# Causal attention scores from three rounded fp32 products on 49 rows instead of six bf16 products on 97 or 128 rows

### What does this kernel compute?

```python
# x: (2, 2048, 256), 16 heads of 16
x = x + local_attention(layernorm(x))                 # groups of 32 within each head
h = layernorm(layernorm(x)) ; h = causal_conv3(h)     # depthwise, 3 taps
q, k, v = split(h @ attn_w) ; q, k = rope(q), rope(k)
scores = where(causal, q @ k.T / sqrt(16), -1e30)     # T = 2048
y = softmax(scores) @ v
x1 = y0 + y @ proj_w                                  # y0 = the first layernorm
out = x + x1 + moe(layernorm(x1))                     # 4 experts, argmax routing
```

### Which lines change?

In the projection stage q and k are transposed as fp32, rounded to the type float32r by ScalarE, and the rest (value less rounded value) is taken by VectorE; 8 row blocks of fp32 are stored instead of 12 of bf16. In the causal stage a head's stack holds three products (rounded by rounded, rounded by rest, rest by rounded) on 48 rows, and the row of maxima below them; even heads lie from partition 0, odd heads from partition 64. Both the score products and those for the maxima use this stack. A pair's two maxima products go to two neighbouring banks and one reduction takes both. The masks are two products of 64 rows each per head. The order of chunks is 2, 1, 3, 0 with the diagonal steps inside chunk 3, and the lead is 18 steps. Maxima go by four transfers from SBUF to SBUF on the SyncE queue, and the weighing is issued in two halves of the columns. The rows of the expert stage's tokens are padded from 513 to 528 values.

```diff
+PARTS_Q = [0, 0, 1]
+PARTS_K = [0, 1, 0]
+R_BASE = [0, 64]
+R_MAX = 3 * D
-XW = 2 * C + 1
+XW = 2 * C + P // 8
...
-                pool.tensor_tensor(r1[:, n % 2, :], qk[:, n % 2, :], parts[:, n % 4, 0, :], ALU.subtract)
-                pool.tensor_tensor(parts[:, m % 4, 2, :], r1[:, m % 2, :], parts[:, m % 4, 1, :], ALU.subtract)
-                act.activation(parts[:, n % 4, 0, :], qk[:, n % 2, :], ACT.Copy)
-                act.activation(parts[:, n % 4, 1, :], r1[:, n % 2, :], ACT.Copy)
...
-                act.activation(PB[:, k % 2, 6:12, i * P:(i + 1) * P], pP[1], ACT.Copy).then_inc(pba_ready, 1)
+                act.activation(PB[:, k % 2, 0:4, i * P:(i + 1) * P], pP[n % 2], ACT.Copy).then_inc(pba_ready, 1)
...
-                dve.tensor_copy(PB[:, k % 2, 0:6, i * P:(i + 1) * P], pP[0]).then_inc(pbd_ready, 1)
+                dve.wait_ge(pba_ready, n + 1)
+                dve.tensor_tensor(PB[:, k % 2, 4:8, i * P:(i + 1) * P], pP[n % 2],
+                                  PB[:, k % 2, 0:4, i * P:(i + 1) * P].bitcast(FP32), ALU.subtract).then_inc(pbd_ready, 1)
...
-                for k in range(12):
-                    a, f = divmod(k, 4)
-                    last = pe.transpose(pP[k // 6][:, k % 6, :], parts[:, n % 4, a, f * P:(f + 1) * P], IDB[:, :])
+                for f in range(4):
+                    last = pe.transpose(pP[n % 2][:, f, :], qk[:, n % 2, f * P:(f + 1) * P], IDF[:, :])
...
+        LEAD = 18
+        CHUNKS = [2, 1, 3, 0]
+        FULL = 2 * TC
+        STEPS = [(c, kt, max(0, kt - TC * c) * P) for c in CHUNKS
+                 for kt in with_diagonal(list(range(TC * c)), list(range(TC * c, TC * (c + 1))))]
+        TAKEN = [max(n for n in range(2 * NS) if PAIRS[n][0] == c) // 2 - LEAD for c in CHUNKS]
+        MROW = {t + 1: q for q, t in enumerate(TAKEN)}
...
-        stk = sb("stk", [P, NPAR, 2, HG, T], BF16)
+        stk = sb("stk", [P, NPAR, 2, HG // 2, T], FP32R)
-        pM = [PS[:, i, :] for i in range(4)]
+        pM = [PS[:, 2 * i:2 * i + 2, :] for i in range(2)]
...
+                for e in range(HG):
+                    r = R_BASE[e % 2] + R_MAX
+                    sp.dma_start(stk32[r:r + 1, g % NPAR, 0, e // 2, c * QC:(c + 1) * QC],
+                                 nmr[TC * e:TC * (e + 1), n % 2, :]).then_inc(m_loaded, 16)
...
-                pool.dma_start(m_dram[n], nmr[:, n % 2, :]).then_inc(m_stored, 16)
-                for x in range(2):
-                    pool.dma_start(stk[M_ROW[x]:M_ROW[x] + 1, g % NPAR, 0, x::2, c * MC * QC:(c + 1) * MC * QC],
-                                   m[x].unsqueeze(0)).then_inc(m_loaded, 16)
...
-                    dve.reduce_max(mx[:, par, TC * (2 * p + x) + i, k:k + 1], s[:, 0:w], AX.X).then_inc(m_got, 1)
+                dve.reduce_max(mx[:, q % 2, 2 * p:2 * p + 2, i, k], pM[n % 2][:, :, 0:width(c, i, k)], AX.X).then_inc(m_got, 1)
...
-                        pe.matmul(out[x][:, w - P:w], IDB[:, :], MQ[:, 0:P], start=False, stop=True).then_inc(m_put, 1)
+                    for x in range(2):
+                        r = rows_of(x, P // 2)
+                        pe.matmul(out[:, x, w - P:w], HV[r, 0, :], MQ[r, 0, :], start=False, stop=False)
+                    for x in range(2):
+                        r = rows_of(x, P // 2)
+                        last = pe.matmul(out[:, x, w - P // 2:w], HV[r, 1, :], MQ[r, 1, P // 2:P], start=False, stop=True)
...
-                rows = slice(0, ROWS[e % 2])
-                last = pe.matmul(o[:, off:QC], stk[rows, g % NPAR, 1, e, kt * P:(kt + 1) * P],
-                                 stk[rows, g % NPAR, 0, e, c * QC + off:(c + 1) * QC], start=True, stop=kt < TC * c)
-                if kt >= TC * c:
-                    last = pe.matmul(o[:, off:off + P], IDB[:, :], MK[:, 0:P], start=False, stop=True)
+                    rows = rows_of(e % 2, R_MAX + 1)
+                    last = pe.matmul(pS[n % 3][:, off:QC], stk[rows, g % NPAR, 1, e // 2, kt * P:(kt + 1) * P],
+                                     stk[rows, g % NPAR, 0, e // 2, c * QC + off:(c + 1) * QC], start=True, stop=not diagonal)
...
+                if diagonal:
+                    for e in heads:
+                        rows = rows_of(e % 2, P // 2)
+                        pe.matmul(pS[(E * s + e) % 3][:, off:off + P // 2], HV[rows, 0, :], MK[rows, 0, 0:P // 2], start=False, stop=False)
+                    for e in heads:
+                        rows = rows_of(e % 2, P // 2)
+                        pe.matmul(pS[(E * s + e) % 3][:, off:off + P], HV[rows, 1, :], MK[rows, 1, :], start=False, stop=True).then_inc(s_done, 1)
...
+                w = (QC - off) // 2
+                cols = slice(off + half * w, off + (half + 1) * w)
+                    last = pe.matmul(pO[HD * j:HD * j + VW, cols], V[:, NT * b + kt, HG * hg + j, :],
+                                     PR[:, (E * s + j) % NP, cols], start=r in BEGIN, stop=r in LAST and half == 1)
...
+                if now:
+                    score(s, (0, 1))
+                for t in items[:1]:
+                    item(*t)
+                if late:
+                    weigh(s - PVLAG, 0)
+                if now:
+                    score(s, (2, 3))
+                for t in items[1:2]:
+                    item(*t)
+                if late:
+                    weigh(s - PVLAG, 1)
```

More of the change, by code:

```diff
@@ L512, in total @@
                 if n >= 2:
-                    pool.wait_ge(hi_ready, n - 1)
-                    pool.wait_ge(r1_ready, n - 1)
+                    pool.wait_ge(pt_done, n - 1)
                 pool.tensor_tensor(qk[:, n % 2, :], ra[:, n % 2, :], rb[:, n % 2, :], ALU.add).then_inc(qk_ready, 1)
[L517 to L532, removed]
+            for n in range(N):
+                total(n)
         @block.scalar
@@ L781, in attend_phase @@
-        beside = {}
-        def width(c, pair):
-            i, k, p = pair
-            return min(QC, P * (TC * c + i + 1) - QC * k)
[L789 to L810, removed]
-        stk = sb("stk", [P, NPAR, 2, HG, T], BF16)
+        LEAD = 18
+        PVLAG = 2
+        NPAR = 2
+        NY = 4
+        CHUNKS = [2, 1, 3, 0]
+        FULL = 2 * TC
+        def with_diagonal(full, diagonal):
+            return full[:FULL] + diagonal + full[FULL:]
@@ new lines, in attend_causal @@
+        STEPS = [(c, kt, max(0, kt - TC * c) * P) for c in CHUNKS
+                 for kt in with_diagonal(list(range(TC * c)), list(range(TC * c, TC * (c + 1))))]
+        PAIRS = [(c, i, k, p) for c in CHUNKS
+                 for i, k in with_diagonal([(i, k) for i in range(TC) for k in range(c)], [(i, c) for i in reversed(range(TC))])
+                 for p in range(HG // 2)]
+        NS = len(STEPS)
+        assert len(PAIRS) == 2 * NS
+        BEGIN = [min(s for s in range(NS) if STEPS[s][0] == c) for c in CHUNKS]
@@ new lines, in attend_causal, with width, beside @@
+        LAST = [max(s for s in range(NS) if STEPS[s][0] == c) for c in CHUNKS]
+        TAKEN = [max(n for n in range(2 * NS) if PAIRS[n][0] == c) // 2 - LEAD for c in CHUNKS]
+        MROW = {t + 1: q for q, t in enumerate(TAKEN)}
+        RESULT = {s + PVLAG + 3: q for q, s in enumerate(LAST)}
+        def width(c, i, k):
+            return min(QC, P * (TC * c + i + 1) - QC * k)
+        def beside(s):
+            items = []
+            if 0 <= s + LEAD < NS * GG:
+                g, r = divmod(s + LEAD, NS)
+                items += [("scores", g, n) for n in (2 * r, 2 * r + 1)]
+            for base in range(s // NS * NS - NS, s // NS * NS + 3 * NS, NS):
+                if 0 <= base < NS * GG and s - base in MROW:
+                    items.append(("maxima", base // NS, MROW[s - base]))
+                if 0 <= base < NS * GG and s - base in RESULT:
+                    items.append(("results", base // NS, RESULT[s - base]))
+            return items
@@ L814, in attend_phase @@
+        FIRST, END = -LEAD, NS * GG + PVLAG + 4
+        order = [item for s in range(FIRST, END) for item in beside(s)]
+        place = {item: n for n, item in enumerate(order)}
+        stk = sb("stk", [P, NPAR, 2, HG // 2, T], FP32R)
+        stk32 = stk[:, :, :, :, :].bitcast(FP32)
         PR = sb("PR", [P, NP, QC], FP32)
@@ L832, in attend_phase @@
         consts = sem("consts")
+        masks = sem("masks")
         zeroed = sem("zeroed")
         zr_ready = sem("zr_ready")
+        on_ready = sem("on_ready")
+        ones_put = sem("ones_put")
         dch = sem("dch")
         stk_loaded = [sem(f"stk_loaded{i}") for i in range(NPAR)]
-        rest_loaded = [sem(f"rest_loaded{i}") for i in range(NPAR)]
         m_put = sem("m_put")
@@ L863, in load_stacks @@
                     sp.wait_ge(s_done, E * NS * (g - NPAR + 1))
-                for n in range(NTERM):
+                for n in range(len(PARTS_Q)):
                     for a in range(2):
-                        rows = pt[b, 4 * TERMS[a][n] + 2 * a + half, r0:r0 + HG * D, :]\
```

(155 more changed lines are left out.)

215 lines of the change are left out of this document (81 added, 134 removed).

### What does the profiler show before the change?

The page is one execution under the profiler, slowest core; times in us unless marked ns, Lnnn a source line. Parts: engine busy times, 40 slices in busy tenths (PEclk is TensorE's granted clock), DMA queues, the critical chain, the costliest instruction groups (busy, mean ns, idle before and its releaser), DMA issues. The chain is left out here.

```text
span 2025.8 us, 33092 instructions
## 1 busy us (share of the span) xinstructions
PE 1672.8 (83%) x12293; PEld 802.4 (40%) x12388; DVE 1204.5 (59%) x2492; ACT 934.3 (46%) x1829; POOL 275.1 (14%) x307
## 2 busy tenths in 40 slices
PE   6887626674589999999999999999786199999997
PEld 3554414442122322323232322322276066666665
DVE  4886668872787887878777887877064021212121
ACT  3652314443066666666666666667734011111111
POOL 1002115566100000000000000000001400000000
PEclk9998758897589999999999999999985599999999
DMA  3001012134711623615040403000083611111110
GB/s 103 3 3 43 12 59 69 67 104 126 101 54 40 120 74 49 133 20 92 4 72 4 68 7 58 16 4 9 8 259 111 154 29 34 30 39 31 39 32 19
DMA packets 86032, 116.42 MB, mean 57 GB/s; under 512 B 27762, under 2 KB 66034, under 8 KB 84851
## 3 DMA queue, kind: packets, MB, share of 16 engines
q1 hardware_dynamic: 76258, 99.02, 20.7%
q0 software_dynamic: 7312, 12.88, 2.6%
q10 hardware_dynamic: 2304, 2.41, 0.4%
HBM read 67.18 MB, written 47.48 MB: 57 GB/s over the span
## 5 line engine op out<-in xcount | busy, mean ns | idle before, releaser
L965 DVE TENSOR_REDUCE mxTB<-PS 128x1 f32<-128x512 f32 (+3 forms) x1280 | 693.3, 603 | 188.8 <-PE PS L1034 95.7
L939 ACT ACTIVATE PRTB<-PS 128x512 f32<-128x512 f32 (+3 forms) x1280 | 608.4, 537 | 277.9 <-PE PS L1065 156.5
L1065 PE MATMUL PS<-stkTB 97*128 97x512 bf16 (+7 forms) x1186 | 353.9, 351 | 5.6 <-ACT PRTB L939 3.4
L1080 PE MATMUL PS<-PRTB,V 128*17 128x512 f32 (+3 forms) x2560 | 295.9, 534 | 41.5 <-ACT OTTB L947 31.6
L1028 PE MATMUL PS<-stkTB 64*128 64x512 bf16 (+3 forms) x1280 | 237.3, 368 | 53.5 <-DMA stkTB<-ptB_dram 28.7
L1473 PE MATMUL PS<-WV,xTD 128*128 x560 | 249.0, 598 | 0.9 <-DVE xTD L1425 0.9
L1443 DVE TENSOR_TENSOR uD<-sgD,PS 128x1024 f32<-128x1024 f32 x35 | 42.7, 1221 | 258.6 <-PE PS L1473 258.6
L1028 PEld LDWEIGHTS PS<-stkTB 64*128 64x128 bf16 x1280 | 61.9, 93 | 335.5 <-DVE mxTB L965 230.6
L1065 PEld LDWEIGHTS PS<-stkTB 97*128 97x128 bf16 (+1 forms) x1280 | 112.6, 98 | 181.8 <-ACT PRTB L939 124.5
L1473 PEld LDWEIGHTS PS<-WV,xTD 128*128 128x128 f32 x560 | 104.9, 192 | 120.0 <-issue 119.9
L1376 ACT ACTIVATE uTD<-PS 128x1024 f32<-128x1024 f32 x35 | 35.8, 1023 | 241.2 <-PE PS L1485 241.2
(11 more groups left out here) (147 smaller groups left out, 1783.7 us busy)
## 6 DMA issues: line engine op xcount, KB each, us to landing
stkTB<-ptB_dram SPq DMA_DIRECT2D x192, 128.0 KB, 8.6
ptB_dram<-PBPB SPq DMA_DIRECT2D x8, 1536.0 KB, 5.9
xs_dram<-ZRTB SPq DMA_DIRECT2D x5, 1795.5 KB, 22.7
xsD<-xs_dram SPq DMA_DIRECT2D x35, 256.5 KB, 2.6
WV<-wv_dram SPq DMA_DIRECT2D x4, 2048.0 KB, 12.1
X<-x_dram SPq DMA_DIRECT2D x8, 512.0 KB, 9.1
x1d_dram<-X SPq DMA_DIRECT2D x8, 512.0 KB, 2.9
y0d_dram<-ADPB SPq DMA_DIRECT2D x2, 2048.0 KB, 12.1
```

The lines of the kernel that those rows point to most:

```text
L939: act.activation(PR[:, n % NP, off:QC], pS[n % 3][:, off:QC], ACT.Exp).then_inc(e_done, 1)
L965: dve.reduce_max(mx[:, par, TC * (2 * p + x) + i, k:k + 1], s[:, 0:w], AX.X).then_inc(m_got, 1)
L1065: last = pe.matmul(o[:, off:QC], stk[rows, g % NPAR, 1, e, kt * P:(kt + 1) * P], stk[rows, g % NPAR, 0, e, c * QC + off:(c + 1) * QC], sta ...
L1080: last = pe.matmul(pO[HD * j:HD * j + VW, off:QC], V[:, NT * b + kt, HG * hg + j, :], PR[:, (E * s + j) % NP, off:QC], start=kt == 0, stop ...
```

### How long did it take before?

| what | value |
|---|---|
| median of three runs | 2031.49 us (2030.26 to 2035.11) |
| profiled execution | 2027.75 us, span 2025.8 us |
| TensorE busy | 1672.8 us (83%) |
| VectorE busy | 1204.5 us (59%) |
| ScalarE busy | 934.3 us (46%) |
| GpSimd busy | 275.1 us (14%) |
| mean granted TensorE clock | 0.918 |
| DMA | 116.42 MB, mean 57 GB/s |

### What did the forecast say?

TensorE bounded steady attention before; after the change VectorE was to bind. From 2031 us, minus 105 (causal stage), minus 10 (projection), plus 10 (chunk 3's maxima and stack loads), gave about 1926 us, range 1855 to 2000.

### What happened to the run time?

The kernel now needs 2.9% more time.

| | before | after |
|---|---|---|
| median, us | 2032.35 (4 runs) | 2107.76 (4 runs, 2079.25 to 2111.98) |
| ratio of the two | | 1.029, 95% interval 1.0185 to 1.0396 |
| profiled execution, us | 2027.75 | 2103.8 |
| mean granted TensorE clock | 0.918 | 0.842 |
| TensorE busy, us | 1672.8 | 1801.4 |

A forecast was written before the change was run, and what follows sets the result against it.

The forecast's parts named there:

- the rival that was named for slower: Rounded fp32 needs two cycles a column at every width; causal step 2.9 us or more, about 2090 us; slower had 0.09.
- The gain of 105 us: Causal stage: about 105 us saved over 320 steps, taken between 55 us (slow masks) and 150 us (masks at bf16 speed).
- Chunk 3's maxima are ready only two steps ahead: 10 us back: Causal stage: late maxima of chunk 3, with stack loads in the same queue, were to cost 10 us.
- A full step falls to about 2.1 us of TensorE; a step averages 2.35 to 2.65 us.: Steady attention: TensorE's full step about 2.1 us; average step 2.65 us with slow masks, 2.35 at bf16 speed, against 2.83.
- the saving of 0.6 us a step: Full attention step: four score slots of about 0.3 us become two, as two heads' scores share the array.
- 0.6 each: Diagonal step: score masks, and the masks of its two maximum pairs, about 0.6 us each at the fp32 transposes' rate.
- VectorE binds: Full attention step: VectorE becomes the limit at 2.35 us a step, 0.36 less than now.
- The price of the joined reduction: Attention maxima: one reduction over two banks put at 1.17 us, where a single 512-wide maximum takes 683 ns.
- Rounded fp32 streams as fast as bf16: Attention products: assumed that a wide rounded-fp32 product streams as fast as bf16; no row showed it.
- The projection stage, "10 us",: Projection stage: two GpSimd subtractions and two ScalarE copies fewer per tile, VectorE holding it nearly as long; 10 us saved.

### Why was the prediction wrong?

The forecast was 1926 us, from 1855 to 2000, with 0.88 for faster; measured were 2107.8 us against 2032.4. The direction was wrong, and so was the rival that was named for slower.

**The main cause is TensorE's clock.** The sum took every duration from a stage that ran at the full clock (granted clock 0.99) and carried it over; it had no term for a fall of the clock. In the changed kernel the clock stands at half (1.2 instead of 2.4 GHz) for long stretches: its mean between 545 and 1400 us is 0.86, so 2 x 0.14 x 855, about 240 us, ran at half clock. Each fall in the steady stretch stands at a wait of TensorE of about 1 us or more. Two kinds of wait do it. One, for the copy of the weighed sums at a chunk's start (0.97 us), is in the kernel before too (1.05 to 1.12 us), where no fall follows. The other (1.33 to 1.64 us) came with the change: the maxima of the longest chunk are ready two steps ahead, and the transfer doesn't make it. With extra products put into both waits, and nothing else changed, the clock was 1.00 from 560 to 1400 us and the kernel took 1985.3 us, 0.975 of before. Its causal stage took 945.8 us, against 1061.2 in the changed kernel and 945.7 before; two of the extra products take 1.11 us, no less than the copy wait they stand in, so no time was won but by the clock. It accounts for the whole growth of 115.5 us. With the first weighing of a chunk issued half a step later and the maxima 19 instead of 18 steps ahead, so that the waits themselves go, it took 1966.5 us, 0.967 of before. With the later weighing alone it took 2001.5 us, 0.983. So the waits, through the clock, turned a gain of about 2.5% into a loss of 2.9%. The gain of 105 us that the sum had for this stage is another matter: even at full clock about 42 us of it are there at most, as worked out below.

**"Chunk 3's maxima are ready only two steps ahead: 10 us back"** sized the wait by its own length, which was about right (five waits of 1.3 to 1.6 us, 7.1 us in total), and missed what follows it. One wait of 1.35 us was followed by 17 us at half clock.

**Why the waits are harmless before and not after** is shown only in part. Replacing the mask products by those of before left the falls. Extra products one step ahead of the waits, not in them, left three falls between 600 and 1400 us and gave 2032.3 us; there the waits were also shorter, 0.83 us. The falls don't need waits of 1 us either: with both kinds taken away, nine short falls stood at waits of 0.48 us, while eleven such waits passed. In the last steps of the stage, where only scores and weighing are left, the changed kernel stood at half clock with TensorE over 95% busy (products take longer at half clock, which raises this share), and the kernel before, with four full-height score products one after another instead of two half-height pairs, kept the full clock at lower busy time. The windows, first after, then before:

```profile
1465.00:1500.00 35.00, 33.72 (x223) 13.43 (x219) 3.55 (x9) 20.32 (x39) 0.00 (x0) 0.50 0.02 5
1500.00:1536.00 36.00, 34.69 (x248) 15.08 (x240) 0.00 (x0) 18.44 (x43) 0.00 (x0) 0.50 0.00 1
```

```profile
1415.00:1460.00 45.00, 39.20 (x260) 10.73 (x262) 1.06 (x4) 36.65 (x79) 1.52 (x3) 1.00 0.02 4
```

This fits a reading in which what the array does counts, not the share of time in which some product runs: the change made the work thinner. With both kinds of wait taken away, the clock fell at 1384 us after 19 us in which TensorE was busy throughout. But with the extra products in the waits the same last steps, as thin, stayed at full clock. So the reading is argued, not shown; no run widened the score products alone. The Trainium skill's page "TensorE: Matmul & The Clock Gate", section "A second HAM failure mode: psum-queue depth-cycling", tells of a kernel whose clock swings because TensorE idles briefly between groups of products; the trace agrees with that for the waits of about 1 us here, and adds that the same waits do nothing in the kernel before.

**"A full step falls to about 2.1 us of TensorE; a step averages 2.35 to 2.65 us."** Even at full clock this was too good. With the waits away, the last maxima of the shortest chunk come at 808.58, 917.45, 1026.13 and 1134.74 us, so a group of 40 steps takes 108.7 us at clock 0.98, which is 2.72 us a step; before, one and the same copy wait ends at 579.56, 693.49 and 807.41 us, so 113.9 us, or 2.85. That is 8 x 5.2, about 42 us, where I took 105 us for the stage. (The whole stage took 930.3 us there, 15.4 less than before, with 82 us at half clock against 24.) The timeline of the changed kernel at full clock shows a half step with wide tiles and, 47 us earlier, a half step across the diagonal:

```profile
1005.06 0.63 PE L1057 MATMUL PS<-PRTB,V 128*17 128x256 f32 x8
...
1005.62 0.49 PE L1030 MATMUL PS<-stkTB 49*128 49x512 f32 x2
...
1005.95 0.40 PE L989 MATMUL PS<-stkTB 48*128 48x512 f32 x2
...
1006.28 0.63 PE L1057 MATMUL PS<-PRTB,V 128*17 128x256 f32 x8
```

```profile
958.22 0.52 PE L1057 MATMUL PS<-PRTB,V 128*17 128x192 f32 x8
...
958.67 0.33 PE L1030 MATMUL PS<-stkTB 49*128 49x128 f32 x2
...
958.84 0.25 PE L1037 MATMUL PS<-MKTB,HVTB 64*128 64x64 f32 x2
958.92 0.31 PE L1040 MATMUL PS<-MKTB,HVTB 64*128 64x128 f32 x2
...
959.06 0.39 PE L989 MATMUL PS<-stkTB 48*128 48x384 f32 x2
...
959.28 0.22 PE L994 MATMUL PS<-MQTB,HVTB 64*128 64x128 f32 x2
...
959.34 0.25 PE L997 MATMUL PS<-MQTB,HVTB 64*128 64x64 f32 x2
...
959.52 0.52 PE L1057 MATMUL PS<-PRTB,V 128*17 128x192 f32 x8
```

Reading start to start: half a weighing costs 0.56 us (1.12 a step; it was 0.98 in one piece, and the sum kept about 1), a pair of scores 0.33 and a pair of maxima 0.33. A full step is 2 x 1.22 = 2.44 us, not 2.1: the step of the sum that failed here is the saving of 0.6 us a step, of which 0.27 came. Four single scores took 2.71 - 0.98 - 2 x 0.33, about 1.07 us, before, and the pairs take 0.66; splitting the weighing gave 0.14 of these 0.41 us back. Across the diagonal the masks cost 0.22 us per half step for the scores and about 0.24 for the maxima (0.44 and 0.48 a step; I had 0.6 each). A half step with only 128 columns of scores and 384 of maxima still takes 1.30 us, more than a wide one.

**"VectorE binds"** came out a tie: two pairs of maxima back to back take 2.36 to 2.45 us against TensorE's 2.44. The price of the joined reduction, 1.17 us forecast, was 1.18 to 1.23 back to back.

**"Rounded fp32 streams as fast as bf16"** held. A pair of 512 columns takes 0.33 us, like the bf16 pair before. Pairs of scores of 384, 256 and 128 columns take 0.28, 0.22 and 0.16 us ahead of the masks, 0.06 us for each 128 columns. The two cycles a column that I named for slower didn't happen.

**The projection stage, "10 us",** gave about 50: its last rows of parts are evacuated at 438 us instead of 488. GpSimd's three operations of about 1.2 us per tile became one, and two of VectorE's operations that touch only SBUF were held up less often (the first convolution tap 807 to 523 ns, the normalisation of the residual 742 to 496 ns, means from 300 us to the stage's end). Undisturbed, the tap takes about 475 ns in both kernels; before, five of 14 took about 1.4 us, after, one 1.1 us. That the quieter GpSimd is the reason is argued, no run shows it by itself. The first maximum product then waits longer for its stack, 41 us after the last evacuation instead of 29, since all of a stack's parts and not two thirds must have landed. That leaves the 37.6 us by which the causal stage began earlier.

### What carries over to other kernels?

A sum of durations from rows at full clock holds only if the clock stays there. When a change makes TensorE's work thinner (fewer rows, pairs side by side, narrow products) or adds a wait of about 1 us, ask what the clock will do at each wait, and look at the granted clock in windows of a few us before trusting any other number. A dependency that is only just late costs far more than its own length then; issuing its consumer half a step later and its producer one step earlier was worth 0.062 of the time before here, about 126 us, and extra products in the waits 0.054, about 110 us. And a clock kept up is not yet a gain: look at what the stage takes at full clock by itself.

### What did the runs show of the hardware?

- The clock falls at 12 of 20 waits of TensorE of 0.96 to 1.64 us met at full clock in one kernel, never at 38 waits of 0.7 to 1.2 us in another, and at 9 of 20 waits of 0.48 us in a third. Once down, it stayed down for 3.4 to 48 us in the first kernel's steady stretch, and to the end of the stage (about 76 us) in the last group, with TensorE over 95% busy.
- The kernel's time goes with the clock (2079 us at a mean clock of 0.855, 2112 us at 0.836), and both vary: four executions of the changed kernel spread over 33 us, and those with the masks of before over 75 us; the four of the kernel before over 5 us.
- Rounded fp32 products on 49 rows, two side by side in two halves of the array, take 0.33 us per pair for 512 columns and 0.16 us for 128, 0.06 us for each 128 columns more. Pairs of bf16 products of 512 columns take 0.33 us too.
- Four small transfers of maxima from SBUF to SBUF, the first issued at 957.86 us, let their consumer go at 961.39 us, 3.5 us later.
